# Where the operands of a selective scan lie: products and decays from PSUM pairs into SBUF, and a fifth product on GpSimd

## The diff under test

The scan always takes its decay from an SBUF buffer dA and its product from an SBUF buffer: dBv where VectorE made it, dBs where GpSimd did. VectorE's product still reads the row of B from PSUM and du from SBUF, and now writes SBUF. The PSUM pairs hold rows of B only, take turns over VectorE's states, and are free when the product has read them. GpSimd makes five products per unit (states 2, 5, 8, 11, 14), VectorE eleven.

```diff
-    ON_POOL = (2, 6, 10, 14)
+    ON_POOL = (2, 5, 8, 11, 14)
...
+        dBv = [sb(f"dBv{k}", [P, N]) for k in range(2)]
...
+        def turn_of(u, n):
+            return (u * NDVE + before(n)) % 2
...
+                    load_b(w, 4)
...
                 def row(w, u, n):
-                    v = w * S + n
-                    pe.wait_ge(h_r, v - 1 + H_0)
+                    pe.wait_ge(dB_r, w * NDVE + before(n) - 1 + B_0)
...
-                        mm = pe.matmul(PB[n % 2][:, lo:hi], sel[:, n, :], bc[u % 2][:, lo:hi], start=True, stop=True)
+                        mm = pe.matmul(PB[turn_of(u, n)][:, lo:hi], sel[:, n, :], bc[u % 2][:, lo:hi], start=True, stop=True)
...
-                    if n in ON_POOL:
-                        act.wait_ge(h_r, v - 1 + H_0)
-                        dst = PB[n % 2][:, 0:N]
-                    else:
-                        act.wait_ge(h_r, v - 3 + H_0)
-                        dst = dA[n % 4][:]
-                    act.activation(dst, dt[k][:], ACT.Exp,
-                                   scale=a_neg[k][:, n:n + 1]).then_inc(dA_r, 1)
+                    act.wait_ge(h_r, v - 3 + H_0)
+                    act.activation(dA[n % 4][:], dt[k][:], ACT.Exp, scale=a_neg[k][:, n:n + 1]).then_inc(dA_r, 1)
...
-                    dve.tensor_tensor(PB[n % 2][:, 0:N], du[u % 2][:], PB[n % 2][:, 0:N], ALU.mult).then_inc(dB_r, 1)
+                    dve.wait_ge(h_r, w * S + n - 1 + H_0)
+                    i = turn_of(u, n)
+                    dve.tensor_tensor(dBv[i][:], du[u % 2][:], PB[i][:, 0:N], ALU.mult).then_inc(dB_r, 1)
...
-                        terms = (PB[n % 2][:, 0:N], dBs[i % 2][:])
+                        term = dBs[i % 2]
...
-                        terms = (dA[n % 4][:], PB[n % 2][:, 0:N])
+                        term = dBv[turn_of(u, n)]
...
-                    dve.tensor_tensor_scan(hs[n % KB][:], *terms,
+                    dve.tensor_tensor_scan(hs[n % KB][:], dA[n % 4][:], term[:],
```

More of the change, by code:

```diff
@@ L516, in mamba_phase @@
         H_0, HC_0, Y_0, STEP_0, YZ_0, O_0, OUT_0, CAR_0, K_0 = 8, 8, 8, 2 * S, 4, 2, 4, 2 * S, 4
-        B_0, P_0 = NDVE, 4
+        B_0, P_0 = NDVE, 8
         ZH = (N + 1) // 2
```

## The computation

```python
dt = softplus(dt_low @ dt_w.T + dt_b)
A = -exp(A_log)
def step(h, inps):
    dt_t, B_t, C_t, u_t = inps
    dA = exp(dt_t[:, :, None] * A)
    h = dA * h + dt_t[:, :, None] * B_t[:, None, :] * u_t[:, :, None]
    y = einsum('bdn,bn->bd', h, C_t)
    return (h, y)
```

## The kernel as it stood

| | us |
|---|---|
| Time before, median of 3 runs | 7219.96 (7215.5 to 7220.94) |
| The profiled execution, its time | 7215.6 |
| Its span | 7213.7 |
| VectorE busy, whole span | 5645.5 (78%) |
| GpSimd busy, whole span | 3119.0 (43%) |
| From 560 to 3350 us (2790 us): VectorE busy | 2625.50 |
| From 560 to 3350 us: TensorE busy | 2436.52 |
| From 560 to 3350 us: GpSimd busy | 2418.22 |
| From 560 to 3350 us: ScalarE busy | 1742.33 |

### One profiled run, no edit

How to read it: one execution, slowest core, us unless ns; L and a number is a source line. 1 busy time by engine, 2 the same in 40 slices (tenths; PEclk the granted TensorE clock), 3 DMA queues, 4 the chain that set the end, 5 groups by cost and what they waited for, 6 DMA issues and landing times. The chain is left out here.

```text
span 7213.7 us, 112723 instructions
## 1 busy us (share of the span) xinstructions
PE 6401.4 (89%) x32797; PEld 2879.1 (40%) x32797; DVE 5645.5 (78%) x8273; ACT 4058.4 (56%) x6184; POOL 3119.0 (43%) x2209
## 2 busy tenths in 40 slices
PE   7878888888888888885799989898999997999999
PEld 3334444444444444443233333343333333333333
DVE  3338999999999999996678787878878784666766
ACT  4446666666666666662256656565656665445544
POOL 2118888888888888885211120202111100111111
PEclk9989999999999999997699999999999998999999
DMA  7515665556555655554110101101010100000000
GB/s 111 82 37 198 204 200 198 202 192 205 196 200 198 202 193 200 197 197 116 26 24 9 24 10 23 19 19 25 9 24 9 24 4 16 18 18 18 18 20 14
DMA packets 383772, 667.33 MB, mean 93 GB/s; under 512 B 251874, under 2 KB 261802, under 8 KB 382986
## 3 DMA queue, kind: packets, MB, share of 16 engines
q1 hardware_dynamic: 377162, 647.10, 29.7%
q0 software_dynamic: 3840, 12.85, 1.1%
q10 hardware_dynamic: 2176, 0.34, 0.0%
HBM read 591.41 MB, written 38.85 MB: 87 GB/s over the span
## 5 line engine op out<-in xcount | busy, mean ns | idle before, releaser
L1583 ACT ACTIVATE at_E<-at_ST 128x512 f32<-128x512 f32 (+3 forms) x2944 | 1412.6, 550 | 1008.7 <-PE at_ST L1443 703.7
L1690 DVE TENSOR_REDUCE at_pm<-at_MX 128x1 f32<-128x512 f32 (+3 forms) x2912 | 1681.0, 623 | 370.8 <-PE at_MX L1419 245.3
L1028 POOL TENSOR_TENSOR mb_hc<-mb_hs,mb_cs 128x785 f32<-128x785 f32 x1024 | 1746.1, 1716 | 373.0 <-DVE mb_hs L963 339.6
L732 PE MATMUL mb_PY<-mb_hc,mb_ident 128*128 128x512 f32 (+1 forms) x4096 | 1525.2, 508 | 0.0
L1419 PE MATMUL at_MX<-at_KS,at_QS 96*128 96x512 bf16 (+3 forms) x2912 | 1063.2, 372 | 93.2 <-DVE at_pm L1690 62.7
L963 DVE TENSOR_TENSOR_SCAN mb_hs<-mb_dA,mb_carry,mb_PB 128x785 f32<-128x785 f32 x576 | 1065.3, 1849 | 90.7 <-DVE mb_PB L947 30.8
L1443 PE MATMUL at_ST<-at_QS,at_KS 98*128 98x512 bf16 (+3 forms) x3488 | 946.1, 331 | 88.6 <-DMA at_QS<-at_m 73.5
L732 PEld LDWEIGHTS mb_PY<-mb_hc,mb_ident 128*128 128x128 f32 x4096 | 760.8, 197 | 629.1 <-issue 520.9
L947 DVE TENSOR_TENSOR mb_PB<-mb_du,mb_PB 128x785 f32<-128x785 f32 x768 | 737.6, 960 | 80.6 <-PE mb_PB L719 68.8
L1462 PE MATMUL at_PO<-at_E,at_V 128*32 128x512 f32 (+3 forms) x6976 | 720.9, 500 | 11.9 <-ACT at_O L1590 11.7
L864 ACT ACTIVATE mb_dA<-mb_dt,mb_a_neg 128x785 f32<-128x785 f32 x768 | 696.3, 939 | 6.0 <-issue 3.0
(11 more groups left out here) (252 smaller groups left out, 8275.6 us busy)
## 6 DMA issues: line engine op xcount, KB each, us to landing
mb_cs<-scratch_bc_rows SPq DMA_DIRECT2D x512, 785.0 KB, 4.4
mb_bs<-scratch_bc_rows SPq DMA_DIRECT2D x256, 392.5 KB, 4.3
tok_img<-in_x_dram SPq DMA_DIRECT2D x16, 784.0 KB, 13.8
at_QS<-at_parts SPq DMA_DIRECT2D x192, 52.0 KB, 2.2
at_QS<-at_parts SPq DMA_DIRECT2D x192, 48.0 KB, 2.1
at_X<-scratch_h SPq DMA_DIRECT2D x8, 800.0 KB, 6.1
mo_x<-scratch_x SPq DMA_DIRECT2D x50, 128.0 KB, 2.4
mo_h<-scratch_h SPq DMA_DIRECT2D x50, 128.0 KB, 2.5
```

The lines of the kernel that those rows point to most:

```text
L732: mm = pe.matmul(PY[:, lo:hi], ident[:], hc[n % KB][:, lo:hi], start=False, stop=n == S - 1, skip_group_check=True)
L1028: pool.tensor_tensor(hc[n % KB][:], hs[n % KB][:], cs[:, n % KB, :], ALU.mult).then_inc(hc_r, 1)
L1583: act.activation(E[(SOFF[j] + e) % 4][:, hh, a:z], ST[ring(par, 2 * (SOFF[j] + e) + hh, 2 * NSI)][:, a:z], ACT.Exp, scale=SC).then_inc(e_r, 1)
L1690: dve.tensor_reduce(pm[:, i % 4, h, c:c + 1], MX[ring(par, TOFF[j] + n, NTI)][:, 0:w], AX.X, ALU.max).then_inc(mx_r, 1)
```

## On the chip

The kernel now needs 17.3% more time.

The changed kernel took 8469.73 us (median of 4 runs, 8467.16 to 8474.21) against 7217.73 us before: a ratio of 1.1735 (95% interval 1.1715 to 1.1755), so 1252 us slower. The profiled execution took 8467.16 us, its span is 8465.4 us.

A forecast was written before the change was run, and what follows sets the result against it. Scans and GpSimd's products taking turns were to bound the scan stage: 29.4 plus 40.5 us, less handovers, some 67 us a unit, 23.5 more than before, 1500 us over 64 units; 8720 us predicted, range 8350 to 9050.

The forecast's parts named there:

- VectorE sets the pace of the scan stage before, at 43.5 us a unit: Scan stage before: sixteen scans take 29.4 us and twelve products 11.5 of VectorE's 43.5 us a unit; GpSimd's 38.6 run in parallel.
- One VectorE product a unit less saves up to 61 us: Scan stage: the change removes one VectorE product a unit, 61 us in 64 units, and some waits for PSUM pairs.
- The expert phase of the trace before shows the exclusion: Expert phase: a two-SBUF-tile VectorE product takes 1.02 us instead of 0.19 beside GpSimd; scans should likewise wait for whole GpSimd products.
- 29.4 us of scans and 40.5 of GpSimd's work are 69.8 us a unit: Scan stage after: scans and GpSimd's products exclude each other, so their times add; only VectorE's own products run beside GpSimd.
- less 2 to 4 us for handovers: Scan stage after: recorded spans overlap about 0.14 us at each of 16 to 32 handovers a unit, leaving some 67 us.
- The way to the other side, 7150 us: Scan stage: no exclusion for scans; VectorE at 42.5 us a unit still leads GpSimd's 40.5; chance of faster 0.08.
- The fifth product adds 1.85 us a unit to the sum: Scan stage: one more GpSimd product du*B of 1.85 us a unit brings GpSimd to 40.5 us.

## Afterwards

### Why the prediction was right, and the term that was off

The main cause: with the change every scan of VectorE reads both of its long operands from SBUF, and it and GpSimd's products, which read SBUF too, run one after the other instead of side by side. It is shown by doing one part alone. With only VectorE's products moved to SBUF, so that twelve of sixteen scans read two SBUF operands, the kernel took 7977 us, and just those scans grew, up to 3.5 us, while the four that kept an operand in PSUM stayed at 1.76 to 1.86 us. With only the decays of GpSimd's four states moved to SBUF, only scans of those states grew, and the kernel took 7360 us. With the change made but VectorE's products put back into PSUM it took 7477 us instead of 8470.

Point by point:

- *VectorE sets the pace of the scan stage before, at 43.5 us a unit.* VectorE was busy for 2625 of 2790 us and its scans showed no waits inside, so this held. After, neither engine's work alone sets the pace: GpSimd's records fill 4028 of 4040 us, but 64 units of its 40.5 us of work a unit are only about 2590 us. Before, it was busy for 2418 us in the stage, and the change adds 64 products of 1.85 us, 118 us: about 1490 of the 4028 us are waits inside instructions. So over a third of a busy share of 99.7% was waiting, and it is the spread between an instruction's minimum and median that tells.
- *One VectorE product a unit less saves up to 61 us.* There was nothing to gain from it, since VectorE waited in its scans (their durations sum to 2678 us after, 1874 before).
- *The expert phase of the trace before shows the exclusion.* A 0.19 us product of two SBUF tiles took 1.02 us beside a GpSimd product there. To read this as a rule for the scan was right: in the stretch looked at in the changed kernel's trace, a scan ends 1.64 to 1.65 us after the GpSimd instruction beside which it began, and the next GpSimd instruction ends 1.69 us after that scan. That the later one waits for the whole other one was a little too strong, as the next step shows.
- *29.4 us of scans and 40.5 of GpSimd's work are 69.8 us a unit (from unrounded terms), less 2 to 4 us for handovers, where one engine's record overlaps the other's: some 67 us.* This is the term that was mis-sized. From the first scan's start at 565 us to the last scan's end at 4595 us a unit took 63.0 us, so 6.8 us come off. The overlap at a handover was taken as 0.14 us from a short instruction; handovers in the changed kernel's trace show about 0.2 us (1.64 us left of a 1.85 us scan, 1.69 of a 1.88 us product). With two handovers for each of sixteen scans that is 6.4 us and 63.4 us a unit. GpSimd's records also overlap where no scan comes between, by 0.04 us in one place (2000.72 plus 1.85 against the next start at 2002.53); over the seven of its 23 instructions a unit that exceed the scans, that is an estimated 0.3 us of the last 0.4. Hence 1252 us more instead of the forecast 1500, 8470 instead of 8720, still inside the range of 8350 to 9050.
- *The way to the other side, 7150 us, needed the exclusion not to hold for the scan.* It did hold: the scans grew to medians of 2.25 to 3.36 us.
- *The fifth product adds 1.85 us a unit to the sum.* Moved from VectorE to relieve it, it cost in the change: with four products the changed kernel took 8342 us, 127 us or 2.0 us a unit less, so this term held. In a serial sum, work moved from an engine that ran beside the sum (0.95 us on VectorE, from PSUM) to one that is in it (1.85 us on GpSimd) is added.

### What to carry to other kernels

Before an operand of VectorE moves from PSUM to SBUF, count how many long SBUF operands each VectorE instruction then reads, and what GpSimd reads in the same stretch: with two against a reading GpSimd, add the two engines' times instead of taking the larger, less about 0.2 us for each handover (measured for scans and products of 1.6 to 1.9 us). The sign is in the durations, not in the idle times: compare minimum, median and maximum of one form, and look for one engine's instructions ending a fixed time after the other's. One operand in PSUM is worth an awkward wait for a pair: the kernel before lost 28 us to VectorE's waits for the decays that it wrote to PSUM, and with the same decays in SBUF it took 145 us more (7360.08 against 7214.88 us).

### What was not expected of the hardware

The turn does not always pass to the engine that waits. In the changed kernel scans and products mostly alternate, and no scan took longer than 3.5 us. In two kernels with fewer scans that read two SBUF operands it was otherwise now and then. With only the decays of GpSimd's four states moved to SBUF, two of 256 such scans took longer than 3.6 us, up to 6.7; with the change made but VectorE's products put back into PSUM, eight of 320, up to 8.0. In one of these, four GpSimd products that followed each other without a gap went ahead of a scan that had begun 0.67 us after the first of them. What decides who goes next was not settled by these runs.
